# Products that nobody reads in TensorE's idle gaps, in a two-layer attention and experts kernel on eight cores

### Which function is being tuned?

```python
x = x + attention_a(layernorm(x))   # causal, 16 heads of 8, keys and values from a latent of 32
x = x + moe(layernorm(x))           # 64 experts of 64, top 6 in 4 of 8 groups, one shared expert of 128
x = x + attention_b(layernorm(x))   # all keys, scores times exp(-0.01*|t-s|), latent of 32
x = x + moe(layernorm(x))           # x is (2, 1024, 128) float32

def _moe_forward(...):
    shared = silu(x @ sg_w.T) * (x @ su_w.T) @ sd_w.T
    scores = sigmoid(x @ gate_w.T) + gate_bias
    # top 4 of 8 groups by their maximum, then the top 6 experts, weights divided by their sum
    h = silu(einsum('th,eih->eti', x, eg_w)) * einsum('th,eih->eti', x, eu_w)
    routed = einsum('eti,ehi,te->th', h, ed_w, comb)
    return shared + routed
```

### What does the change do?

A helper issues float16 products of the 128x128 identity with 512 columns of a constant table. They are put at nine places of TensorE's instruction stream, each into a PSUM bank that isn't in use at the time. Three of the places have a new wait ahead of them besides.

```diff
--- before.py
+++ after.py
@@ -188,6 +188,13 @@
 LOGITS = 6
 
 
+def stay_busy(nc, w, dst, products):
+
+    for _ in range(products):
+        nc.tensor.matmul(dst, w["ident_h"][:, :], w["pick"][:, 0:BANK // P, :].rearrange("p m c -> p (m c)"),
+                         start=True, stop=True)
+
+
 def norm_phase(nc, ph, x, tiles, w, xnT, bank, halves=None, attention=None, start=None):
 
 
@@ -207,6 +214,7 @@
         "shift_ready", "turned", "xnT_ready", "high_ready", "logits_ps")
     xn_ready = [ph.sem(f"xn_ready{k}") for k in range(chunks)]
     by_dve = range(1 if chunks > 1 else 0, chunks)
+    IDLE = LOGITS + 1
     if start:
         x_loaded = [ph.sem(f"x_loaded{k}") for k in range(chunks)]
 
@@ -316,6 +324,7 @@
                     last.then_inc(attn_turned, 1)
                 for k in range(chunks):
                     turn(k)
+                stay_busy(nc, w, bank(IDLE), 2)
                 for k in range(chunks):
 
                     pe.wait_ge(attn_ready, k + 1)
@@ -323,8 +332,11 @@
                         last = nc.tensor.matmul(bank(2 + k % 2)[:, columns(t)], attnT[:, t * P:(t + 1) * P], wo[:, :],
                                                 start=True, stop=True)
                     last.then_inc(out_ps, 1)
+                stay_busy(nc, w, bank(IDLE), 11)
             elif start:
                 pe.wait_ge(ident_loaded, 16)
+            else:
+                stay_busy(nc, w, bank(IDLE), 12)
 
             def logits(k):
 
@@ -340,7 +352,11 @@
                 if halves and t % per == per - 1 and t >= per:
                     logits(t // per - 1)
             if halves:
+                if chunks == 1:
+                    stay_busy(nc, w, bank(IDLE), 3)
                 logits(chunks - 1)
+                if chunks == 1:
+                    stay_busy(nc, w, bank(IDLE), 3)
 
         @block.scalar
         def _(act):
@@ -583,6 +599,10 @@
 
             pe.wait_ge(weight_split, 1)
             for j, (s, c) in enumerate(jobs):
+                if j == 2:
+
+                    pe.wait_ge(raw_ready, chunks)
+                    stay_busy(nc, w, bank(0), 18)
                 pe.wait_ge(side_split[c], 1)
                 if j == 2:
 
@@ -594,6 +614,9 @@
                     last = nc.tensor.matmul(bank(k)[:, t % per * P:(t % per + 1) * P], plain3[:, t * P:(t + 1) * P],
                                             wu[:, 0, STACKS2 * P:WU2], start=True, stop=True)
                 last.then_inc(v_ps, 1)
+
+            pe.wait_ge(k_stacked, 2)
+            stay_busy(nc, w, key_bank(1), 10)
 
         @block.scalar
         def _(act):
@@ -1440,11 +1463,16 @@
                     last.then_inc(slot_full, 1)
                 elif kind == "MT":
 
+                    if g == 0:
+                        stay_busy(nc, w, bank(O_BANK), 14)
                     pe.wait_ge(max_ready, g + 1)
                     nc.tensor.transpose(at[0:MR, 0:P], row_max[:, :], ident[:, :]).then_inc(slot_full, 1)
                 elif kind == "ON":
                     if a == 0:
 
+                        if g == NG - 1:
+                            pe.wait_ge(exp_done, NG * NS * HG)
+                            stay_busy(nc, w, bank(S_BANKS), 2)
                         pe.wait_ge(o_ready, (g + 1) * O_BANKS)
                     for q in range(o_tiles):
                         last = nc.tensor.transpose(at[:, q * P:(q + 1) * P],
```

### Where does the old version spend its time?

One profiled execution on the slowest core, in us unless ns is written; L12 is line 12 of the kernel. 1 busy time (PEld: TensorE's weight loads), 2 busy tenths in 40 slices (PEclk: granted clock), 3 DMA queues, 4 the chain that ended last, 5 costly groups with the idle time before them and its releaser, 6 DMA issues. The chain is left out here.

```text
span 525.3 us, 8086 instructions; the slowest of 8 cores (520.4 to 525.3 us)
## 1 busy us (share of the span) xinstructions
PE 438.6 (84%) x2619; PEld 210.7 (40%) x2619; DVE 345.5 (66%) x953; ACT 308.1 (59%) x562; POOL 204.3 (39%) x264
## 2 busy tenths in 40 slices
PE   1967998999988587999999999948548888866996
PEld 0322443233322452444444444424223444433885
DVE  5389899898920466995665666645787788026564
ACT  2765885598998163555555555535605875844564
POOL 9014355043964212455555555542400110201564
PEclk9986999799999756999999999987875999995998
DMA  5434221212100018000000000000100000000000
GB/s 128 127 98 108 72 77 32 60 38 55 46 2 0 2 34 213 1 1 1 1 0 2 1 1 0 0 2 0 19 22 1 2 0 1 3 0 2 1 2 10
DMA packets 12633, 15.32 MB, mean 29 GB/s; under 512 B 2448, under 2 KB 11152, under 8 KB 12272
## 3 DMA queue, kind: packets, MB, share of 16 engines
q1 hardware_dynamic: 12592, 14.81, 11.3%
HBM read 13.06 MB, written 0.13 MB: 25 GB/s over the span
## 5 line engine op out<-in xcount | busy, mean ns | idle before, releaser
L1920 POOL TENSOR_TENSOR hl_moe<-hidden_moe,hh_moe 128x512 f16<-128x512 f32 (+1 forms) x99 | 98.9, 999 | 100.3 <-ACT hh_moe L1766 99.2
L1766 ACT ACTIVATE hh_moe<-hidden_moe 128x512 f16<-128x512 f32 (+1 forms) x99 | 55.4, 559 | 83.1 <-DVE hidden_moe L1886 81.7
L1886 DVE TENSOR_TENSOR hidden_moe<-ps,gated_moe 128x512 f32<-128x512 f32 (+1 forms) x96 | 57.9, 603 | 61.9 <-DVE gated_moe L1878 48.0
L1086 ACT ACTIVATE prob_attention<-ps 128x512 f32<-128x512 f32 x144 | 74.9, 603 | 23.4 <-PE ps L1034 23.1
L1595 PE MATMUL ps<-xl,wh 128*128 128x512 f16 (+1 forms) x198 | 71.4, 361 | 1.7 <-PEq L225 1.7
L1596 PE MATMUL ps<-xh,wl 128*128 128x512 f16 (+1 forms) x198 | 71.4, 361 | 0.0
L1597 PE MATMUL ps<-xh,wh 128*128 128x512 f16 (+1 forms) x198 | 71.1, 359 | 0.0
L1009 PE MATMUL ps<-k_stack,q_stack 128*128 128x512 f16 (+1 forms) x192 | 56.3, 367 | 9.4 <-DVE half_max_attention L1176 4.5
L1176 DVE CUSTOM_DVE_ANT_0 junk_attention<-ps,w_causal 128x512 bf16<-128x512 f32 (+3 forms) x128 | 54.8, 484 | 5.4 <-PE ps L1009 5.1
L1878 DVE SCALAR_TENSOR_TENSOR gated_moe<-ps,act_g_moe 128x512 f32<-128x512 f32 (+1 forms) x96 | 57.0, 594 | 0.6 <-PE ps L1597 0.2
L1784 ACT ACTIVATE act_g_moe<-ps 128x512 f32<-128x512 f32 (+1 forms) x99 | 50.5, 511 | 5.7 <-PE ps L1597 5.7
(11 more groups left out here) (170 smaller groups left out, 695.0 us busy)
## 6 DMA issues: line engine op xcount, KB each, us to landing
raw_weights_attention<-in_experts SPq DMA_DIRECT2D x33, 192.0 KB, 2.7
w_pick<-in_pick SPq DMA_DIRECT2D x1, 1024.0 KB, 12.7
q_stack<-q_flat SPq DMA_DIRECT2D x16, 64.0 KB, 2.0
w_k_decay<-in_k_decay SPq DMA_DIRECT2D x1, 960.0 KB, 11.7
w_b_wu<-in_b_wu SPq DMA_DIRECT2D x1, 864.0 KB, 8.1
x_first<-in_x SPq DMA_DIRECT2D x2, 256.0 KB, 3.7
x_tok<-in_x_own_order SPq DMA_DIRECT2D x1, 512.0 KB, 14.5
q_stack<-max_neg_attention SPq DMA_DIRECT2D x32, 1.0 KB
```

The source lines that it names most:

```text
L1086: nc.scalar.activation(prob[:, n % PROBS, i, 0:width], bank(S_BANKS + t % ST_BANKS)[:, 0:width], ACT.Exp, scale=scale).then_inc(exp_done, 1)
L1766: nc.scalar.activation(hh[:, u % RING, :], hidden[:, u % RING, :], ACT.Copy).then_inc(high_done, 1)
L1886: nc.vector.tensor_tensor(hidden[:, u % RING, :], turn_bank("P", u)[:, 0:width], gated[:, u % RING, :], ALU.mult)\
L1920: nc.gpsimd.tensor_tensor(hl[:, u % RING, :], hidden[:, u % RING, :], hh[:, u % RING, :], ALU.subtract)\
```

### What were the times without the change?

| | before |
|---|---|
| median of 3 runs | 527.36 us (526.46 to 527.82) |
| the profiled execution | 527.36 us |
| its span, slowest core | 525.3 us (the cores: 520.4 to 525.3) |
| mean granted TensorE clock of the cores | 0.896 to 0.902 |
| PE busy | 438.6 us (84%), 2619 products |
| DVE busy | 345.5 us (66%) |
| ACT busy | 308.1 us (59%) |
| POOL busy | 204.3 us (39%) |

### What was predicted before the run?

TensorE was taken to bound only parts of the stretches touched. Gains of 4.0 us less a loss of 3.2 us left 0.8 us, rounded to 1.0: 526.4 us, between 522.5 and 530.0.

### What happened to the run time?

Run time went up by 0.62%.

The changed kernel takes 530.78 us (median of 4 runs), the kernel before 527.43 us beside it: ratio 1.0062, 95% interval 1.0041 to 1.0082. That is 0.6% slower, where 526.4 us had been forecast. One more run of each kernel was made with this pair, so before has 527.43 here instead of 527.36. One execution of the changed kernel (580.48 us) fell in a slower state of the chip, as did one each in experiments two and four and one of the 25 of the kernel before that were made beside the experiments; ratios and means over cores leave these out, and without them the medians are 530.60 us (changed), 531.18 us (two) and 527.23 us (four).

The account below looks back on a forecast made before the run.

Parts of the forecast that it names:

- 4.0 us of gains elsewhere: Norm 2, norm 3 with projection 2, and norm 4: estimated gains of 1.3, 2.2 and 0.5 us, together 4.0 us.
- The fourteen products, forecast as a net loss of 3.2 us: Second attention's front: the products follow the gap, take about 5.2 us, and 1.5 to 2.2 come back; net loss 3.2.
- Norm 2, forecast 1.3 us gained: Second norm: eleven products fill the gap, giving back about 2.1 us; two on the path cost 0.8; net gain 1.3.
- Norm 3 and projection 2, forecast 2.2 us gained: First key products and followers run at full clock until ScalarE's weight copy and VectorE's split bound: gain about 2.2 us.
- Norm 4, forecast 0.5 us gained: Fourth norm: an estimated gain of 0.5 us, since its chain is VectorE's.
- the case in which the gains vanish: Norms' gains vanish behind VectorE and ScalarE while the fourteen products cost their full 5.9 us at half clock: 530 us.

Follow-up runs that it names:

- two: The kernel before with only the fourteen products ahead of the maxima's transpose added: 531.34 us, ratio 1.0078.
- four: The changed kernel without the fourteen products and without the pairs ahead of the output products in norms 2 and 4: 527.29 us, ratio 0.9996.

### Why was the prediction wrong?

The forecast was 526.4 us, between 522.5 and 530.0; the kernel takes 530.78 us. The main cause of the measured outcome is the fourteen products in the second attention. They stand behind the wait for the sixteen score slots, which ends only with VectorE's last maximum, so they don't fill the gap but lengthen the path: the transpose of the row maxima comes 3.95 us later. With them taken out of the changed kernel it took 527.55 us (before: 527.29 us); with them alone added to the kernel before it took 531.34 us; issued ahead of that wait instead, 527.21 us. That they would lose had been forecast; what was wrong is the 4.0 us of gains elsewhere that were to outweigh it.

- **The fourteen products, forecast as a net loss of 3.2 us: right in kind and nearly in size.** They were put at 5.2 us, less 1.5 to 2.2 us that the keys after them give back. In the changed kernel they lasted 4.60 us on core 2, the maxima's transpose came 3.95 us later, and the keys gave back 1.22 us. Taken out of the changed kernel they gave back 3.1 us. Added alone to the kernel before they cost about 4 us, as the clock was half for nearly all of their 5.6 to 6.1 us.
- **The step that failed: 4.0 us of gains in the norms, the second projection and their followers.** The run without the fourteen keeps all these products and ties with the kernel before, ratio 1.0001 (0.9992 to 1.0011). The sum was made as if a filled gap kept the clock up for all the work behind it, and as if faster products there shortened the path. Where the first held, the second didn't:
  - *Norm 2, forecast 1.3 us gained; about 0.7 us lost* (0.60 longer, 0.24 shorter, and 0.35 longer in the expert stage). The pair of products at half clock cost 0.57 us: without it the stretch fell from 9.15 to 8.58 us. The eleven held the clock at full through the gap, but it fell 1.8 to 2.4 us after the first of the eight transposes on every core: amid the last of them on cores 0, 4 and 7, just behind them on the other five. Nearly all the logits' products came after the fall; on core 2 they took 3.51 us (3.68 before).
  - *Norm 3 and projection 2, forecast 2.2 us gained; 0.25 us measured.* Norm 3 became 0.34 us shorter. On cores 1, 2, 5 and 6 the clock fell at its end, and the first key products of projection 2 took 2.05 us for a pair, as before. On cores 0, 3, 4 and 7 it stayed full for about 9 us more, and the pair took 1.10 us, as forecast; yet projection 2 took 26.63 us there on average, against 26.78 us on the same four cores before. So with the clock kept the stage gained some 0.15 us and not 2.2: ScalarE and VectorE bound it, which the forecast had named but priced at far too little.
  - *Norm 4, forecast 0.5 us gained; 0.16 us gained there, and 0.32 us lost in the expert stage behind it.* The first units of the experts behind it ran at full clock and ended sooner, but the routing had to be waited for as before; the clock fell meanwhile and rose 0.5 us later in the stage than before.
- **Some gains of clock turned into a fall elsewhere.** In the changed kernel the clock fell once more inside attention 2, at 434 to 437 us on all eight cores, where it had stayed full on all eight before; that stretch is 0.76 us longer. Without the fourteen it fell there on two cores of eight, and the stretch was 0.47 us longer.
- **The range's upper end, 530.0 us,** had been set as the case in which the gains vanish and the fourteen products cost 5.9 us. The first half of that case is what happened. The bound doesn't follow from its own terms: 527.4 plus 5.9, less the 1.5 to 2.2 us that come back, is 531.1 to 531.8 us, and even with the forecast loss of 3.2 us and no gains the sum is 530.6 us. A range made of its own terms would have held the result.

Windows of the changed kernel, core 2, at the ends of norm 2 and norm 3 (length, then busy us and count of PE, PEld, DVE, ACT, POOL, then PEclk, DMA share and GB/s):

```profile
184.00:185.00 1.00, 0.89 (x6) 0.50 (x5) 0.96 (x5) 0.58 (x3) 0.00 (x0) 1.00 0.00 0
185.00:186.00 1.00, 1.00 (x6) 0.70 (x6) 0.16 (x1) 1.00 (x3) 0.00 (x0) 0.88 0.00 0
186.00:187.00 1.00, 1.00 (x7) 1.00 (x6) 0.71 (x2) 0.98 (x3) 0.00 (x0) 0.50 0.00 0
...
352.00:353.00 1.00, 0.75 (x5) 0.35 (x3) 0.37 (x2) 0.81 (x2) 0.00 (x0) 1.00 0.00 0
353.00:354.00 1.00, 0.30 (x1) 0.33 (x2) 0.00 (x0) 0.71 (x2) 0.34 (x1) 0.50 0.00 0
```

PE timeline of the changed kernel, core 2, at the same places: added products (L194), transposes (L351), logits (L345) and the first key products (L590).

```profile
179.56 2.54 PE L194 MATMUL ps<-w_pick,w_ident_h 128*128 128x512 f16 x11
183.37 2.17 PE L351 MATMUL ps<-w_ident,xn_norm 128*128 128x128 f32 x8 [1.27 <-ACT xn_norm L372]
185.54 3.51 PE L345 MATMUL ps<-w_gate,xnT 128*128 128x64 f32 x16
...
347.30 2.75 PE L194 MATMUL ps<-w_pick,w_ident_h 128*128 128x512 f16 x12 [1.04 <-PEq L1690]
350.61 2.14 PE L351 MATMUL ps<-w_ident,xn_norm 128*128 128x128 f32 x8 [0.57 <-ACT xn_norm L372]
353.70 2.05 PE L590 MATMUL ps<-attn_tok,w_b_wk 128*128 128x512 f32 x2 [0.94 <-PEq L233]
```

Before, the eight transposes of norm 2 took 2.48 us and the key pair 2.05 us. The added products did their work up to the transposes, which themselves gained only 0.31 us on this core. That each waits for ScalarE's or VectorE's next tile is the likely reason. Then the clock was lost: in norm 2 at 185.75 us, 0.2 us behind the transposes and while TensorE was still shown as busy, in norm 3 at 353.0 us, in the 0.94 us of idle time at the block's end. What of the idle time and what of the transposes made it fall was not separated by a run. The Trainium skill, in "TensorE: Matmul & The Clock Gate", part 4 ("PE-mode transpose"), states that a transpose in this mode doesn't count as busy in the way a product does. A fall so close behind eight transposes fits that, but 1.27 us of idle time stood ahead of them, and they themselves ran at full clock (granted 1.00 up to 185.6 us), so the trace doesn't settle it.

Core 0 of the changed kernel is one of the four on which the clock was kept into projection 2. Its first key products, latents (L595), the eighteen added products (L194) and the keys behind them, VectorE's last values, and two windows:

```profile
353.57 1.10 PE L590 MATMUL ps<-attn_tok,w_b_wk 128*128 128x512 f32 x2 [0.94 <-PEq L233]
...
364.01 2.02 PE L595 MATMUL ps<-kv_project,w_b_wd 128*96 128x512 f32 x2 [4.03 <-ACT kv_project L640]
...
370.27 4.05 PE L194 MATMUL ps<-w_pick,w_ident_h 128*128 128x512 f16 x18
374.15 1.47 PE L749 MATMUL ps<-sides,wu 96*128 96x512 f16 x8
...
372.31 0.74 DVE L671 TENSOR_TENSOR q_value_project<-ps,w_q_decay 128x256 f32<-128x256 f32 x2
...
358.00:362.00 4.00, 1.98 (x7) 0.95 (x5) 2.88 (x5) 1.67 (x4) 1.29 (x2) 1.00 0.00 0
362.00:366.00 4.00, 1.99 (x3) 0.90 (x4) 2.77 (x5) 2.87 (x5) 0.32 (x1) 0.59 0.00 0
```

TensorE was done sooner and then waited 4.03 us for ScalarE's copy, where it waits 1.63 us before; in this wait the clock fell, and the products behind it ran at half. ScalarE's scaled copy of the weights and VectorE's split of them are next to each other at the stage's start, and were as long after as before (2.21 and 2.55 us on core 2). VectorE's last split of the sides began 15.70 us after the first key product on core 0, and 15.92 us before: the whole lead of TensorE gave 0.2 us there. Besides, the eighteen added products end too late on this core: the keys behind them begin at 374.15 us, 1.1 us after VectorE's last values (373.05 us), where before they began 0.15 us after. On core 2 the eighteen ended in time, and the keys waited for VectorE. DVE timeline of the changed kernel, core 2:

```profile
355.92 2.55 DVE L664 SCALAR_TENSOR_TENSOR wu<-w_b_wu,wu_high_project 96x2304 f16<-96x2304 f32 x1 [3.55 <-ACT wu_high_project L623]
```

### What carries over to other kernels?

A product that fills a gap must stand ahead of the wait that makes the gap. An engine with one instruction stream spends its idle time at the first wait that isn't met, and everything written behind that wait comes late: find that wait in the program (here the one for free slots, not the one for the maxima that the gap's row names in the kernel before), and put the filler in front of it. Such fillers pay only if the next work on the path both needs TensorE's clock and is reached before the clock falls again; read the granted clock at the work that is to profit, on every core, and not in the gap or as the kernel's mean. And since the slowest core counts, a gain on most cores need not show in the kernel's time.

### What did the runs show of the hardware that wasn't expected?

- The mean granted clock rose from about 0.90 to about 0.93 with no time gained: the kernel without the fourteen products had 0.923 to 0.929 and took 527.55 us against 527.29 us.
- The same fourteen products took 3.19, 4.60 and 6.04 us in three kernels, by what TensorE had done before them: issued straight behind its work they ran at full clock on six of the eight cores (3.19 us) and on two mostly at half (4.87 us); behind 3.84 us of idle time they began at half on all.
- One program, one execution, and the clock differs by core: in the changed kernel it fell at the end of norm 3 on four cores and about 9 us later on the other four, with the same instructions ahead of it.
- A clock fall can move into a stretch in which nothing was added. In the changed kernel it fell at about 435 us in the middle of attention 2, behind a stretch in which TensorE was busy for 0.89 of 2 us, and before it didn't fall in that stage once it was up, though TensorE was as little busy there (0.77 of 2 us). Windows of the changed kernel (first two rows) and of the kernel before (last two), core 2:

```profile
433.00:435.00 2.00, 0.89 (x9) 0.44 (x7) 1.25 (x5) 1.21 (x3) 0.00 (x0) 0.98 0.00 0
435.00:437.00 2.00, 2.00 (x25) 1.00 (x24) 1.12 (x3) 0.60 (x1) 0.00 (x0) 0.50 0.00 0
...
433.00:435.00 2.00, 0.77 (x7) 0.50 (x8) 1.26 (x5) 1.66 (x4) 0.00 (x0) 1.00 0.00 0
435.00:437.00 2.00, 2.00 (x33) 1.15 (x31) 1.30 (x3) 0.60 (x1) 0.00 (x0) 1.00 0.03 8
```
